# Attention scores of a six-stage kernel: high and low parts of queries and keys in the spare rows of each head's block

### What is the reference?

```python
HH, HEAD_DIM, R, LD = 8, 8, 4, 64
scores = jnp.einsum('bhqd,bhkd->bhqk', q, k) / jnp.sqrt(jnp.float32(HEAD_DIM))
scores = jnp.where(mask, scores, -jnp.inf)          # causal
att = jax.nn.softmax(scores, axis=-1)
return jnp.einsum('bhqk,bhkd->bhqd', att, v)

lq, lk, lv = jnp.split(local_x @ w_lqkv + b_lqkv, 3, axis=-1)
compressed = x.reshape(Bx, Tx // R, R * C) @ w_comp + b_comp
gq, gk, gv = jnp.split(compressed[..., LD:] @ w_gqkv + b_gqkv, 3, axis=-1)
```

### Which lines change?

Queries and keys are projected with each head's 8 weight columns repeated four times, so that its 32 rows hold four copies. ScalarE writes the high parts in the type float32r, signed or zeroed by a per-row constant (`parts`); VectorE subtracts them from the projection, which leaves high or low parts by row. The four copies give high·high, low·high, high·low and low·low in one float32r product. Copy 0 of the keys is then spread by ScalarE into the four masked copies, read from SBUF. VectorE no longer makes masked keys of the second half. The tiles move from `scratch` to an area that shares memory with the expert stages.

```diff
+    copy = q[:, 0] % 32 // DH
+    low_q, low_k = copy % 2 == 1, copy >= 2
+    parts = np.stack([np.where(low_q, scale, -scale), np.where(low_q, scale, 0.0), np.where(low_k, 1.0, -1.0), np.where(low_k, 1.0, 0.0)], 1)
...
+        _, QT, KTm, gQ, gKm = overlaid(("before_parts", [P, CHUNK + P], F32), ("QT", [P, 2, CHUNK], F32R), ("KTm", [P, 2, 4, CHUNK], F32R),
+                                       ("gQ", [P, 2, P], F32R), ("gKm", [P, 2, 4, P], F32R))
...
# TensorE, project(): waits on the new parts
-                    pe.wait_ge(q.queries_copied, m * NQ + 1)
+                    pe.wait_ge(q.split_ready, m * NSPLIT + 1)
-                    pe.wait_ge(q.keys0_copied, m + 1)
+                    pe.wait_ge(q.split_ready, m * NSPLIT + 2)
-                    pe.wait_ge(q.queries_copied, m * NQ + 2)
+                    pe.wait_ge(q.split_ready, m * NSPLIT + 3)
-                    pe.wait_ge(q.keys1_copied, m + 1)
+                    pe.wait_ge(q.split_ready, m * NSPLIT + 4)
...
# ScalarE
+            def masked(out, keys):
+                for r_ in (1, 2, 3, 0):
+                    ins = nc.scalar.activation(out(r_), plain(keys), ACT.Copy, scale=own_rows[:, r_:r_ + 1])
+                return ins
-                    nc.scalar.mul(QT[:, step, :], X1[:], SCALE).then_inc(q.queries_copied, 1)
-                elif step == "keys":
-                    for r_ in range(4):
-                        ins = nc.scalar.activation(KTm[:, 0, r_, :], X0[:], ACT.Copy, scale=own_rows[:, r_:r_ + 1])
+                    nc.scalar.activation(QT[:, step, :], X1[:], ACT.Copy, scale=parts[:, 0:1]).then_inc(q.high_ready, 1)
+                elif step in ("keys", "keys1"):
+                    nc.scalar.activation(KTm[:, g, 0, :], X0[:], ACT.Copy, scale=parts[:, 2:3]).then_inc(q.high_ready, 1)
+                elif step in ("own keys", "own keys1"):
+                    act.wait_ge(q.split_ready, m * NSPLIT + (2, 4)[g])
+                    masked(lambda r_: KTm[:, g, r_, :], KTm[:, g, 0, :]).then_inc((q.keys0_copied, q.keys1_copied)[g], 1)
...
                     if u == 0:
                         project(n, 1)
+                        project(n, "keys1")
+                    if u == 2:
+                        project(n, "own keys1")
...
+                    if u == AT_GLOBAL + 2:
+                        project(n, "own global")
...
-                    for step in (0, "keys"):
+                    for step in (0, "keys", "own keys"):
                         project(n + 1, step)
# VectorE
-                elif step in (0, 1):
-                    v.wait_ge(q.proj_ready, m * NPROJ + 5)
-                    for r_ in (2 * step, 2 * step + 1):
-                        ins = nc.vector.tensor_scalar(KTm[:, 1, r_, :], X0[:], own_rows[:, r_:r_ + 1], None, ALU.mult)
+                elif step in ("Q0", "K0", "Q1", "K1", "gQ", "gK"):
+                    v.wait_ge(q.high_ready, m * NSPLIT + (k + 1, NSPLIT)[k == 4])
+                    low = parts[:, 1:2] if k % 2 == 0 else parts[:, 3:4]
+                    nc.vector.scalar_tensor_tensor(out=into, in0=ins_, scalar=low, in1=plain(into), op0=ALU.mult, op1=ALU.subtract) \
+                        .then_inc(q.split_ready, 1)
...
-                    if u in (AT_KEYS, AT_KEYS + 1):
-                        project(n, u - AT_KEYS)
+                    if u == AT_KEYS:
+                        project(n, "Q1")
+                        project(n, "K1")
...
                     if u == AT_GLOBAL + 1:
+                        project(n, "gQ")
+                        project(n, "gK")
                         project(n, "global")
+                    if u == NU and not last:
+                        project(n + 1, "Q0")
+                        project(n + 1, "K0")
...
# layouts()
-        p = np.zeros((w.shape[0], 2, 4, 32), w.dtype)
-        p[..., 0:DH] = w.reshape(-1, 2, 4, DH)
-        return p.reshape(-1, 2, P)
+        p = np.broadcast_to(w.reshape(-1, 2, 4, 1, DH), (w.shape[0], 2, 4, 4, DH))
+        return np.ascontiguousarray(p).reshape(-1, 2, P)
```

More of the change, by code:

```diff
@@ L63, in constants @@
     iota = np.tile(np.arange(E), (P, TPC, 1))
+    copy = q[:, 0] % 32 // DH
+    low_q, low_k = copy % 2 == 1, copy >= 2
+    scale = np.float32(DH ** -0.5)
+    parts = np.stack([np.where(low_q, scale, -scale), np.where(low_q, scale, 0.0), np.where(low_k, 1.0, -1.0), np.where(low_k, 1.0, 0.0)], 1)
     aside = SLOTS + np.arange(TILES * 2)[None, :] * P + q
@@ L78, in constants @@
         "c_own_rows": (q // 32 == np.arange(4)).astype(f),
+        "c_parts": parts.astype(f),
     }
@@ L735, in build @@
         yL, cgx = view(CHUNK, rows=L1, at=0), view(P, rows=L1)
-        QT, KTm, gQ, gKm = view(2, CHUNK), view(2, 4, CHUNK), view(2, P), view(2, 4, P)
+        placed[0] += 2 * CHUNK + 2 * 4 * CHUNK + 2 * P + 2 * 4 * P
         Vx = sb("Vx", [P, TPC + 1, HH, VW])
-        own_rows = sb("own_rows", [P, 4])
+        own_rows, parts = sb("own_rows", [P, 4]), sb("parts", [P, 4])
+        plain = lambda a: a.bitcast(F32)
         negm = sb("negm", [P, 2, 4])
@@ L748, in build @@
                         (bcomp, "bcomp"), (wlpT, "wlpT"), (wgpT, "wgpT"), (wgate_l, "wgate_l"), (wgate_g, "wgate_g"),
-                        (amask, "c_mask_b"), (spreadM, "c_spread"), (own_rows, "c_own_rows")]
+                        (amask, "c_mask_b"), (spreadM, "c_spread"), (own_rows, "c_own_rows"), (parts, "c_parts")]
         UNITS = []
@@ L764, in build @@
         Oh = Ob[:, 0:(TPC + 1) * HH * VW].rearrange("p (t h w) -> p t h w", h=HH, w=VW)
-        NPROJ, NQ = 8, 3
+        NPROJ, NSPLIT = 8, 6
         class AttnSems:
@@ L775, in __init__ @@
                 self.proj_ready = stage_sem(s, "proj_ready")
+                self.high_ready = stage_sem(s, "high_ready")
+                self.split_ready = stage_sem(s, "split_ready")
                 self.keys0_copied = stage_sem(s, "keys0_copied")
@@ L780, in __init__ @@
                 self.compressed_copied = stage_sem(s, "compressed_copied")
-                self.queries_copied = stage_sem(s, "queries_copied")
                 self.scores_ready = stage_sem(s, "scores_ready")
@@ L820, in project @@
                     if not zero:
-                        pe.wait_ge(q.global_keys_copied, m)
+                        pe.wait_ge(q.split_ready, m * NSPLIT)
                     for j in range(TPC):
@@ L869, in scores @@
                         pe.wait_ge(q.keys0_copied, n + 1)
-                        pe.wait_ge(q.queries_copied, n * NQ + 1)
+                        pe.wait_ge(q.split_ready, n * NSPLIT + 1)
                         if not first:
@@ L876, in scores @@
                         pe.wait_ge(q.keys1_copied, n + 1)
-                        pe.wait_ge(q.queries_copied, n * NQ + 2)
+                        pe.wait_ge(q.split_ready, n * NSPLIT + 3)
                     if u == GLOBAL:
-                        pe.wait_ge(q.queries_copied, n * NQ + NQ)
+                        pe.wait_ge(q.split_ready, n * NSPLIT + 5)
                         pe.wait_ge(q.global_keys_copied, n + 1)
@@ L977, in attn_scalar @@
         def attn_scalar(act, s, q):
-            SCALE = DH ** -0.5
+            def masked(out, keys):
+                for r_ in (1, 2, 3, 0):
+                    ins = nc.scalar.activation(out(r_), plain(keys), ACT.Copy, scale=own_rows[:, r_:r_ + 1])
+                return ins
             def project(m, step):
@@ L989, in project @@
                         act.wait_ge(q.scores_ready, m * NU)
-                    nc.scalar.mul(QT[:, step, :], X1[:], SCALE).then_inc(q.queries_copied, 1)
-                elif step == "keys":
-                    act.wait_ge(q.proj_ready, m * NPROJ + 2)
-                    for r_ in range(4):
-                        ins = nc.scalar.activation(KTm[:, 0, r_, :], X0[:], ACT.Copy, scale=own_rows[:, r_:r_ + 1])
-                    ins.then_inc(q.keys0_copied, 1)
+                    nc.scalar.activation(QT[:, step, :], X1[:], ACT.Copy, scale=parts[:, 0:1]).then_inc(q.high_ready, 1)
+                elif step in ("keys", "keys1"):
+                    g = int(step == "keys1")
+                    act.wait_ge(q.proj_ready, m * NPROJ + (2, 5)[g])
+                    nc.scalar.activation(KTm[:, g, 0, :], X0[:], ACT.Copy, scale=parts[:, 2:3]).then_inc(q.high_ready, 1)
+                elif step in ("own keys", "own keys1"):
+                    g = int(step == "own keys1")
+                    act.wait_ge(q.split_ready, m * NSPLIT + (2, 4)[g])
+                    masked(lambda r_: KTm[:, g, r_, :], KTm[:, g, 0, :]).then_inc((q.keys0_copied, q.keys1_copied)[g], 1)
                 elif step == "global":
                     act.wait_ge(q.proj_ready, m * NPROJ + 7)
[L998 to L1002, removed]
+                    nc.scalar.activation(gQ[:].rearrange("p g t -> p (g t)"), X0[:, 0:2 * P], ACT.Copy, scale=parts[:, 0:1]).then_inc(q.high_ready, 1)
```

(24 more changed lines are left out.)

### Where does the old version spend its time?

The page is one execution under the profiler, slowest core; times in us unless marked ns, Lnnn a source line. Parts: engine busy times, 40 slices in busy tenths (PEclk is TensorE's granted clock), DMA queues, the critical chain, the costliest instruction groups (busy, mean ns, idle before and its releaser), DMA issues. The chain is left out here.

```text
span 1892.4 us, 23603 instructions
## 1 busy us (share of the span) xinstructions
PE 1247.1 (66%) x6114; PEld 927.9 (49%) x6177; DVE 1265.2 (67%) x4089; ACT 720.8 (38%) x1409; POOL 845.5 (45%) x843
## 2 busy tenths in 40 slices
PE   4059679999999939937889989710001000799998
PEld 4048546667766728825667654400001000576766
DVE  7225376676676635536788766489999997466765
ACT  2136444444444416725655635400000000355554
POOL 3755570333220134547766540045555553255554
PEclk9999878898998959968999999855555555799999
DMA  9123210000000013310000006900001002000000
GB/s 338 47 73 108 75 34 1 23 23 20 15 19 5 12 40 89 95 45 24 18 16 12 1 1 126 163 0 1 1 1 46 1 1 45 0 6 11 6 11 12
DMA packets 85250, 73.98 MB, mean 39 GB/s; under 512 B 18111, under 2 KB 78915, under 8 KB 83588
## 3 DMA queue, kind: packets, MB, share of 16 engines
q1 hardware_dynamic: 76068, 55.59, 11.5%
q0 software_dynamic: 8192, 16.79, 3.0%
q10 hardware_dynamic: 864, 0.20, 0.1%
HBM read 37.43 MB, written 35.13 MB: 38 GB/s over the span
## 5 line engine op out<-in xcount | busy, mean ns | idle before, releaser
L346 POOL TENSOR_TENSOR s_h_low<-s_hf,s_h_high 128x512 fp32r<-128x512 f32 (+1 forms) x288 | 353.3, 1232 | 331.4 <-ACT s_h_high L342 330.7
L1860 POOL DMA_INDIRECT slots_in<-s_queries,s_to_slot x128 | 128.1, 1001 | 362.1 <-DVE s_to_slot L1810 325.8
L342 ACT CAST s_h_high<-s_hf 128x512 fp32r<-128x512 f32 (+1 forms) x288 | 170.3, 591 | 44.9 <-DVE s_hf L489 25.4
L560 ACT ACTIVATE s_ga<-bank 128x512 f32<-128x512 f32 x192 | 115.1, 600 | 177.2 <-PE bank L622 176.8
L1013 ACT ACTIVATE s_scratch<-bank,s_negm 128x128 f32<-128x128 f32 (+1 forms) x320 | 108.6, 410 | 162.2 <-DVE s_negm L1099 161.6
L620 PE MATMUL bank<-s_x_high,s_m_high 128*128 128x512 f32 x384 | 162.0, 422 | 0.0
L621 PE MATMUL bank<-s_x_low,s_m_high 128*128 128x512 f32 x384 | 156.1, 407 | 0.0
L622 PE MATMUL bank<-s_x_high,s_m_low 128*128 128x512 f32 x384 | 154.9, 403 | 0.0
L1375 PE MATMUL bank<-s_wo,s_scratch 128*128 128x128 f32 x64 | 13.0, 395 | 206.5 <-DMA s_scratch<-by_channel_o 206.5
L890 PE MATMUL bank<-s_scratch 128*128 128x512 f32 x224 | 133.3, 679 | 0.9 <-ACT s_scratch L994 0.9
L1642 POOL TENSOR_TENSOR s_qS<-s_m_memory,s_scratch 128x2048 f32<-128x2048 f32 x16 | 64.9, 4058 | 150.5 <-DVE s_m_memory L1570 150.5
(11 more groups left out here) (285 smaller groups left out, 3445.6 us busy)
## 6 DMA issues: line engine op xcount, KB each, us to landing
s_qS<-slots_in SPq DMA_DIRECT2D x32, 256.0 KB, 3.1
slots_out<-s_ab_s SPq DMA_DIRECT2D x32, 256.0 KB, 2.4
slots_in<-s_hf SPq DMA_DIRECT2D x5, 1024.0 KB, 10.9
s_m_weights<-m_weights SPq DMA_DIRECT2D x3, 1024.0 KB, 10.9
s_m_weights<-m_weights SPq DMA_DIRECT2D x1, 2304.0 KB
s_x<-x SPq DMA_DIRECT2D x4, 512.0 KB, 10.3
slots_in<-s_queries,s_to_slot POOLq DMA_INDIRECT x128
s_qS<-slots_in SPq DMA_DIRECT2D x16, 128.0 KB, 2.3
```

Of the source, the lines that this page charges most:

```text
L342: return copy(high, whole)
L346: return eng.tensor_tensor(low, whole, high.bitcast(F32), ALU.subtract)
L560: nc.scalar.activation(ga[:, j % 2, :], A[j % 2][:], mix.func).then_inc(q.ga_ready, 1)
L1860: nc.gpsimd.indirect_dma_start(slots_in, bass.IndirectOffsetOnAxis(to_slot[:, t, k:k + 1], 0), xn_ring[:, m, t % TPC, :], None).then_inc(q ...
```

### How long did it take before?

| | |
|---|---|
| median of 3 runs | 1895.61 us (1892.15 to 1898.16) |
| profiled execution, its own time | 1894.22 us |
| span of the profiled execution | 1892.4 us |
| TensorE matmul busy | 1247.1 us (66%) |
| VectorE busy | 1265.2 us (67%) |
| ScalarE busy | 720.8 us (38%) |
| GpSimd busy | 845.5 us (45%) |
| mean granted TensorE clock | 0.829 |
| first to last score product (line 890) | 253.4 to 663.5 us |

### What happened to the run time?

The edit cost 6.8% of the run time.

The changed kernel takes 2024.24 us, the median of 4 runs (2016.58 to 2033.0), against 1896.88 us before (1892.15 to 1898.8): the ratio is 1.068, with a 95% interval of 1.063 to 1.073. It is 127 us slower, where 29 us faster had been forecast.

The account below looks back on a forecast made before the run. The prediction took TensorE to bound the attention stage, with VectorE becoming as busy after the change. Of 78 us saved it counted 47, less 18 given back: 29 us off 1895.6, so 1867 us, range 1842 to 1890.

Parts of the forecast that it names:

- the stage is bound by TensorE: Attention stage: in a 52 us chunk matmuls busy for 48.7 us, VectorE for 37.2, ScalarE for 23.5.
- a unit, the work on one tile of scores, saves about 0.7 us of TensorE: Attention score product: the mask product would follow at 0.23 us instead of 0.94, saving about 0.7 us a unit.
- counted 47 us of them: Attention stage: about 60% of the 78 us counted, since VectorE becomes as busy as TensorE, its work bunched in particular units.
- counted at 18 us: Time given back at each chunk's end and early in each chunk: some 2.2 us for each of 8 chunks.
- the 1 to 1.5 us forecast: Each chunk's end: masked keys wait for subtractions and hold ScalarE when local heads are to be copied, 1 to 1.5 us.
- The prediction's strongest rival: Attention chunks: a quarter of the saving kept, added ScalarE and VectorE work paid in full, 1914 us; slower given 0.07.

### Why was the prediction wrong?

The main cause of the 127 us is TensorE's granted clock. The attention stage was bound by TensorE before and after the change, and its clock went from 0.90 of full speed to 0.52. Making the score product a single float32r pass, with only the type and the place of its operands changed, cost 95 us (1993.6 against 1898.6 us) and brought the clock of the stage down to 0.52 in one profiled execution and 0.59 in another. Issuing that same product four times over, so that TensorE streamed about as much as in float32, gave 90 us of it back (1903.6 us, clock 0.89). The rest of the loss is work that ScalarE and VectorE were given: with the product left in float32 and all of that work kept, the kernel took 1936.9 us against 1894.7, 42 us more. The two shares, 95 and 42, make 137 us taken one by one; together they cost 127. The same work cost 31 us where the single float32r product was there already (2024.2 against 1993.6 us), and 33 us where that product was issued four times (1936.5 against 1903.6 us); in these two pairs the times come from different sets of runs, between which the kernel before moved by up to 4 us.

Point by point:

- That the stage is bound by TensorE was right: matmuls busy for 48.7 of 52 us in a chunk before, for 66.1 of 68 after, with VectorE waiting on it 126 us in place of 42 before the row maxima.
- That a unit, the work on one tile of scores, saves about 0.7 us of TensorE was nearly right at full clock. In a stretch where the changed kernel had it, a unit took 1.69 us in place of 2.30, a saving of 0.61 us, because the next product started 0.32 us behind the score product and not 0.23.
- The step that failed is the one that multiplied this saving by 112 units, "somewhat more where the granted clock is low", to 78 us, and then counted 47 us of them. It took the clock of the stage as given, when the change itself takes away much of what TensorE streams there: the score product was 0.94 us of a 2.30 us unit, the largest piece. At half clock the unit takes 3.23 us, 0.93 more than before at full clock; as an estimate, 112 such units lose 104 us where 78 were to be gained. With the projections and the router's products, which run at half clock too, the stage grew by 125 us. That the clock cannot be taken as given is what the Trainium skill says in "TensorE: Matmul & The Clock Gate", Part 1: "the default state is throttled, and activity releases the throttle". Here the traces agree: the clock of the stage was 0.52, 0.64 and 0.84 with one, two and four float32r products a unit.
- Being busy did not hold the clock. For two whole chunks (524 to 660 us of the changed kernel) it stood at 0.50 while matmuls were busy 97% of the time, 49 us of it without a gap. The Trainium skill, in "TensorE: Matmul & The Clock Gate", under "HAM oscillation", ties the fall to the time in which TensorE idles between groups of matmuls. This trace agrees only in part: a wait of 1.16 us does precede a fall at about 491 us of the changed kernel, but in the two chunks TensorE was without a running matmul for only 1.9 us of 68 each, and the clock stayed low. The Trainium skill, in "Trainium Kernel Development and Optimization", under Performance Expectations, calls matmul busy time a bad metric for how close a kernel is to its limit; this trace agrees, since the busy share of the stage went up from 94% to 96% while it lost 125 us.
- The cost of the work added on ScalarE and VectorE was counted at 18 us and measured at 42. The durations were about right: 0.71 us for a high copy and for a masked copy and 0.74 for a subtraction, against 0.6 to 0.7 assumed. The effect was about 5 us in each chunk, not 2.2. At the chunk's end ScalarE's copy of the local heads came 0.8 us later, near the 1 to 1.5 us forecast. One place was not in the sum: in the middle of the chunk the masked copies of the global keys hold ScalarE, and the router's product waits 0.61 us in five chunks. In four of them the clock then falls, for 20 us in all; with half of that lost and the waits themselves, an estimate is 13 of the 42 us. The fifth wait was not followed by a fall, so the wait as the cause of the falls is not shown. What the sum had no term for is the clock again: with the additions alone it was 0.86 over 445 us in place of 0.90 over 417. An estimate from these two rows: the time at the low level went from about 83 to 125 us, and half of each is lost, so some 21 of the 42 us, the falls in the middle of the chunk included. That half was not isolated by a run.
- The prediction's strongest rival, that VectorE and ScalarE already pace the units and the time is 1914 us, named the right direction and the wrong mechanism. They do hold TensorE back a little at full clock, but for nearly all of the stage they waited for TensorE.

What stays open: which property of the stream counts, and whether a kernel with the single product once per unit can be kept at full clock. The repeated products both put streaming back and leave TensorE further behind the other engines, so that it waits less. That the clock stayed low over 49 us without a gap speaks for the stream; whether a fall needs a wait was not separated by a run. Repeating the product gives the clock back only by spending the time that was saved: with all of the change in place, twice is 1994 to 2050 us and four times 1936 us, and with the product alone four times is 1904 us, all over the kernel before. No kernel was tried that fills in narrower products, or at other places.

### What carries over to other kernels?

Before taking work away from TensorE in a stage that it bounds, ask what the rest of its stream is made of. Here it was small transposes and products of 9 columns with a weight load each, and with the wide float32 product gone the clock stayed low. Price such a change at both levels of the clock, since a quarter less work (1.69 us for 2.30) at half the rate is a loss. And when a stage gets slower with TensorE busy throughout, read the granted clock before looking for waits; a run that repeats the suspect product without using the result tells in one number whether work on TensorE is what is missing.

### What did the runs show of the hardware that was not expected?

- TensorE stayed at 1.2 GHz over two chunks of 68 us with matmuls busy 97% of the time, and over 49 us of them without any gap. Less work without gaps was not enough to raise the clock.
- Redundant matmuls can pay for themselves: three more float32r products in each of 112 units took a kernel from 1993.6 to 1903.6 us, and the changed kernel from 2024 to 1936 us. Neither came under the kernel before.
- Where the clock of the stage was lost times scatter more. The kernel with the product alone gave 1966 to 2008 us over its six runs, where the kernel before stayed within 1891 to 1902.
